# A six-stage decoder on eight cores: retention, FFN, attention, WKV and Bitnet behind the scan, with their order and overlap changed

### What does this kernel compute?

```python
x = _layernorm(x + mamba(x))                    # selective scan
x = _layernorm(x + retention(x, ctx, ctx))      # A = max(|sum_b masked|, 1) couples all sequences
x = _layernorm(x + ternary_ffn(x))              # h = relu(x W1)^2; h / rms(h) @ W2
x = _layernorm(x + attention(x))                # 16 heads, 4 kv heads, rope, causal
x = _layernorm(x + wkv(w, u, k=x, v=ctx))
x = _layernorm(x + bitnet_ffn(x))               # int8-like activations, ternary weights

def step(carry, kv_t):                          # wkv, over the 64 tokens of a sequence
    p, q, o = carry
    no = max(o, u + kt)
    A, E = exp(o - no), exp(u + kt - no)
    y = (A * p + E * vt) / (A * q + E)
    no2 = max(w + o, kt)
    A2, E2 = exp(w + o - no2), exp(kt - no2)
    return (A2 * p + E2 * vt, A2 * q + E2, no2), y
```

### What was edited?

- Semaphores between the two programs are cleared by one instruction over a range on SyncE, where four engines cleared them one by one.
- At the end of the scan's stage the last two sums come ahead of the output projections.
- GpSimd's clears for Bitnet and attention stand before retention's normalizations, those for WKV are VectorE's and lie within retention.
- In the ternary FFN the output product of a tile comes ahead of its sum of squares on TensorE; for the last tile TensorE adds up all 1024 squares, with no reduction on VectorE. Two pieces of weight rounding move to attention.
- WKV's methods are split into pieces. Half 0 starts within attention, half 1 ends within Bitnet.
- WKV's `a2` and the exponential `ex` lie in PSUM, where they were in SBUF; waits guard the banks that Bitnet shares with them.

The diff, cut to its core (arguments passed through, the old WKV methods, and the unchanged pieces that got new names are left out; `act_keys`, `act_states`, `dve_output` and `pe_result` hold the instructions of the old methods for one half):

```diff
@@ -76,12 +76,13 @@
 
 def clear_semaphores(nc, sems):
 
+    numbers = sorted(s.num for s in sems)
+    first, last = numbers[0], numbers[-1]
+    assert numbers == list(range(first, last + 1))
     with nc.Block() as block:
-        for i, engine in enumerate((block.sync, block.scalar, block.gpsimd, block.vector)):
-            @engine
-            def _(eng, mine=sems[i::4]):
-                for s in mine:
-                    eng.sem_clear(s)
+        @block.sync
+        def _(sp):
+            sp.sem_clear(range(first, last + 1))
 
 
 def skewed(eng, n, depth, work):
@@ -739,18 +740,15 @@
 
                     pe.wait_ge(scanned, SLOTS * NG - 1)
                     pe.wait_ge(back_copied, k0 + 3)
-                    for q in (0, 1):
-                        for c in range(3):
-                            project(q, c)
                     sum_half(s0 + 2)
+                    sum_half(s0 + 3)
                     pe.wait_ge(scanned, SLOTS * NG)
-                    for q in (2, 3):
+                    for q in range(QT):
                         for c in range(2):
                             project(q, c)
-                    sum_half(s0 + 3)
-                    for q in (2, 3):
+                    turn(3, bank_p)
+                    for q in range(QT):
                         project(q, 2)
-                    turn(3, bank_p)
 
                     pe.wait_ge(back_copied, k0 + 4)
@@ -1417,15 +1415,18 @@
                 nc.scalar.activation(self.yt[:, q % 2, e, :], self.sh.b[1 + q % 2][:, e * P:(e + 1) * P], ACT.Identity,
                                      scale=self.gamma[:, e:e + 1], bias=self.beta[:, e:e + 1]).then_inc(self.yt_ready, 1)
 
-    def pool(self, pool):
-
+    def pool(self, pool, clears):
+
+        pool.wait_ge(self.a_ready, 2)
+        for clear in clears:
+            clear(pool)
         pool.wait_ge(self.sh.const_ready, CONSTANTS)
         for q in range(NT):
             self.gn.inverse(pool, q)
         for q in range(NT):
             self.ln.inverse(pool, q)
 
-    def dve(self, dve):
+    def dve(self, dve, rwkv):
         nc, sc = self.nc, self.sc
         nc.vector.tensor_copy(sc[0:SEQ], self.s_acc[0:SEQ, :, 0:SEQ]).then_inc(self.sc_ready, 1)
         nc.vector.tensor_copy(sc[SEQ:P], self.s_acc[SEQ:P, :, SEQ:P]).then_inc(self.sc_ready, 1)
@@ -1446,6 +1447,7 @@
             dve.wait_ge(self.absolute, b + 2)
             nc.vector.tensor_scalar(self.a_t[r, :, r], self.a_t[r, :, r], 1.0, None, ALU.max).then_inc(self.a_ready, 1)
         self.sh.constants(dve)
+        rwkv.clear_before()
         o_of = lambda q: self.sh.a[q // 2][:, q % 2 * DM:(q % 2 + 1) * DM]
         for q in range(NT):
 
@@ -1465,6 +1467,7 @@
                 self.ln.apply(dve, norm[0], self.ln.s[:, norm[0], :])
             if add:
                 q, par = add
+                rwkv.clear_beside(q)
 
                 dve.wait_ge(self.out_ready, q + 1)
                 dve.wait_ge(self.out_in, 64)
@@ -1497,7 +1500,7 @@
     def pe(self, pe, bit):
         nc, a, b = self.nc, self.sh.a, self.sh.b
 
-        def work(turn, hidden, output):
+        def work(turn, hidden, output, mean):
             if turn:
                 q, par = turn
@@ -1521,6 +1524,23 @@
                                                 start=(k == 0), stop=(k == KD - 1))
                     if f % 4 == 3:
                         last.then_inc(self.h_ready, 1)
+            if mean and mean[0] < NT - 1:
+                q, par = mean
+
+                pe.wait_ge(self.sums_ready, q + 1)
+                if q:
+                    pe.wait_ge(self.ms_eps, q)
+                nc.tensor.matmul(b[0][:, q:q + 1], self.sums[:, par], self.sh.one[:], start=True, stop=True).then_inc(self.ms_ready, 1)
+                if q == 1:
+                    bit.quant_pe(pe, 1, a[0])
+            if output and output[0] == NT - 1:
+                q, par = output
+
+                pe.wait_ge(self.sq_ready, 2 * q + 2)
+                pe.wait_ge(self.xT_copied, NT)
+                for c in range(CH):
+                    last = nc.tensor.matmul(b[3][:, 0:1], self.sq[:, par, c * P:(c + 1) * P], self.sh.one[:], start=(c == 0), stop=(c == CH - 1))
+                last.then_inc(self.ms_ready, 1)
             if output:
                 q, par = output
 
@@ -1533,15 +1553,9 @@
                     last = nc.tensor.matmul(a[2 + par][:, 0:DM], self.h2[:, par, c * P:(c + 1) * P], self.w2[:, c, :],
                                             start=(c == 0), stop=(c == CH - 1))
                 last.then_inc(self.out_ready, 1)
-
-                pe.wait_ge(self.sums_ready, q + 1)
-                if q:
-                    pe.wait_ge(self.ms_eps, q)
-                last = nc.tensor.matmul(b[0][:, q:q + 1], self.sums[:, par], self.sh.one[:], start=True, stop=True)
-                last.then_inc(self.ms_ready, 1)
-                if q < 2:
-                    bit.quant_pe(pe, q, a[0])
-        skewed(pe, NT, 3, work)
+                if q == 0:
+                    bit.quant_pe(pe, 0, a[0])
+        skewed(pe, NT, 4, work)
 
     def act(self, act, bit):
         nc, b = self.nc, self.sh.b
@@ -1568,8 +1582,8 @@
 
                     act.wait_ge(self.h2_ready, 2 * q + half + 1)
                     nc.scalar.activation(self.sq[:, par, part], self.h2[:, par, part], ACT.Square).then_inc(self.sq_ready, 1)
-                if q < 2:
-                    bit.quant_act(act, q)
+                if q in (1, 2):
+                    bit.quant_act(act, q - 1)
         skewed(act, NT, 2, work)
 
@@ -1595,36 +1609,34 @@
                     nc.vector.tensor_tensor(self.h2[:, par, part], self.r[:, par, part], self.r[:, par, part], ALU.mult).then_inc(self.h2_ready, 1)
             if output:
                 q, par = output
+                column = b[0][:, q:q + 1] if q < NT - 1 else b[3][:, 0:1]
+
+                dve.wait_ge(self.ms_ready, q + 1)
+                nc.vector.tensor_scalar(self.ms[:, q:q + 1], column, 1.0 / HID, 2.0 ** -23, ALU.mult, ALU.add).then_inc(self.ms_eps, 1)
+            if sums and sums[0] < NT - 1:
+                q, par = sums
 
                 dve.wait_ge(self.sq_ready, 2 * q + 2)
                 if q >= 2:
                     dve.wait_ge(self.ms_ready, q - 1)
                 nc.vector.tensor_reduce(self.sums[:, par], self.sq[:, par].rearrange("p (c t) -> p t c", t=P), AX.X, ALU.add).then_inc(self.sums_ready, 1)
-            if output:
-                q, par = output
-                if q == 2:
-                    bit.quant_below(dve, 1)
-                if q == 3:
-                    bit.quant_above(dve, 1)
-
-                dve.wait_ge(self.ms_ready, q + 1)
-                nc.vector.tensor_scalar(self.ms[:, q:q + 1], b[0][:, q:q + 1], 1.0 / HID, 2.0 ** -23, ALU.mult, ALU.add).then_inc(self.ms_eps, 1)
             if norm:
                 self.ln.apply(dve, norm[0], self.ln.s[:, norm[0], :])
             if output:
+                q, par = output
 
                 dve.wait_ge(self.hr_ready, q + 1)
                 dve.wait_ge(self.out_ready, q + 1)
                 nc.vector.scalar_tensor_tensor(self.ln.s[:, q, :], a[2 + par][:, 0:DM], self.hr[:, q:q + 1], self.before.xn[:, q, :],
                                                ALU.mult, ALU.add).then_inc(self.ln.summed, 1)
                 self.ln.stats(dve, q, self.ln.s[:, q, :], self.ln.summed, q + 1)
-                if q == 0:
-                    bit.quant_scale(dve, 0, a[0])
-                    bit.quant_below(dve, 0)
-                if q == 1:
-                    bit.quant_above(dve, 0)
-                    bit.quant_scale(dve, 1, a[0])
-        skewed(dve, NT, 4, work)
+            if sums and sums[0] == 0:
+                bit.quant_scale(dve, 0, a[0])
+                bit.quant_below(dve, 0)
+                bit.quant_above(dve, 0)
+            if output and output[0] == 2:
+                bit.quant_scale(dve, 1, a[0])
+        skewed(dve, NT, 5, work)
 
 
@@ -1764,6 +1777,8 @@
                                 self.pT[rows, par, j, b * SEQ:(b + 1) * SEQ], v[rows, i % 3, (2 * j + odd) % 4, :],
                                 start=True, stop=True)
                 last.then_inc(self.pv_ready, 1)
...
+            copied(out, self.attT_ready, self.attT, lambda par: px[:, DM:] if out[0] < NT - 1 else pq[:, 0:DM], self.attT_copied)
+            if out and out[0] == NT - 2:
+                rwkv.act_keys(act, 0)
             if sco:
                 i, par = sco
 
@@ -1841,6 +1858,10 @@
                 self.ln.apply(dve, norm[0], self.ln.s[:, norm[0], :])
             if rot:
                 i, par = rot
+                if i == 2:
+                    bit.quant_below(dve, 1)
+                if i == 3:
+                    bit.quant_above(dve, 1)
 
                 dve.wait_ge(self.qkv_ready, i + 1)
                 nc.vector.tensor_tensor(self.qk[:, par, :], pv[:, 0:DM + NK], self.b_qkv[:, 0:DM + NK], ALU.add).then_inc(self.qk_biased, 1)
...
+                if i == NT - 1:
```

(201 more changed lines are left out.)

121 lines of the change are left out of this document (30 added, 91 removed).

### What did one profiled run look like?

How to read it: one execution, slowest core, us unless ns; L and a number is a source line. 1 busy time by engine, 2 the same in 40 slices (tenths; PEclk the granted TensorE clock), 3 DMA queues, 4 the chain that set the end, 5 groups by cost and what they waited for, 6 DMA issues and landing times. The chain is left out here.

```text
span 1154.6 us, 17463 instructions; the slowest of 8 cores (1147.3 to 1154.6 us)
## 1 busy us (share of the span) xinstructions
PE 993.7 (86%) x6722; PEld 738.3 (64%) x6722; DVE 938.3 (81%) x982; ACT 673.0 (58%) x1110; POOL 839.5 (73%) x502
## 2 busy tenths in 40 slices
PE   4589989999998999899989999998998967867134
PEld 1256667767776877677777767776886845745012
DVE  3289889888989898999889989988988736747976
ACT  2675686578558855975687578558765313313223
POOL 0387799789978996999799879978998813221611
PEclk9789999999999999999999999999999978879556
DMA  5400150026001401230141015001600224100000
GB/s 136 147 1 1 29 183 1 1 72 186 1 17 59 147 1 38 92 92 1 38 120 64 1 39 182 2 19 38 196 12 1 66 81 135 37 1 1 0 1 18
DMA packets 39875, 65.12 MB, mean 56 GB/s; under 512 B 21616, under 2 KB 28528, under 8 KB 35056
## 3 DMA queue, kind: packets, MB, share of 16 engines
q1 hardware_dynamic: 39792, 64.01, 18.3%
HBM read 60.07 MB, written 3.93 MB: 55 GB/s over the span
## 5 line engine op out<-in xcount | busy, mean ns | idle before, releaser
L1032 POOL TENSOR_TENSOR m_h<-m_h,m_c_b 128x1024 f32<-128x1024 f32 x255 | 598.3, 2371 | 85.5 <-DVE m_h L1134 85.3
L1134 DVE TENSOR_TENSOR_SCAN m_h<-arena,m_bu 128x1024 f32<-128x1024 f32 x256 | 570.6, 2270 | 38.9 <-PE m_bu L497 37.7
L842 ACT ACTIVATE arena<-m_delta,m_a_neg 128x504 f32<-128x504 f32 x512 | 335.0, 710 | 50.0 <-DVE m_h L1134 50.0
L497 PE MATMUL m_bu<-arena,m_duT 64*128 64x256 f32 x2048 | 273.4, 401 | 33.2 <-DVE m_h L1134 32.9
L521 PEld LDWEIGHTS m_y<-m_ident,m_h 128*128 128x128 f32 x2048 | 232.8, 143 | 72.0 <-issue 61.8
L521 PE MATMUL m_y<-m_ident,m_h 128*128 128x128 f32 x2048 | 273.9, 277 | 0.0
L497 PEld LDWEIGHTS m_bu<-arena,m_duT 64*128 64x128 f32 x2048 | 186.9, 190 | 90.1 <-DVE m_h L1134 52.6
L1051 POOL TENSOR_TENSOR arena<-m_ident,m_bT 128x1024 f32<-128x1024 f32 x32 | 61.3, 1915 | 21.0 <-ACT m_bT L911 21.0
L575 PE MATMUL m_bank_q<-m_w_in,m_xg 128*128 128x128 f32 x512 | 63.2, 277 | 2.5 <-DVE m_sz L1183 2.5
L575 PEld LDWEIGHTS m_bank_q<-m_w_in,m_xg 128*128 128x128 f32 x512 | 60.1, 193 | 3.0 <-DVE m_sz L1183 2.7
L661 PE MATMUL m_bank_q<-m_w_out,m_sz 128*128 128x256 f32 x224 | 53.0, 379 | 0.0
(11 more groups left out here) (335 smaller groups left out, 1333.6 us busy)
## 6 DMA issues: line engine op xcount, KB each, us to landing
m_c_b<-c_scr SPq DMA_DIRECT2D x32, 1024.0 KB, 6.8
m_xg<-in_xT SPq DMA_DIRECT2D x32, 128.0 KB, 3.6
m_xtok<-in_x SPq DMA_DIRECT2D x8, 512.0 KB, 7.0
m_cg<-in_cT SPq DMA_DIRECT2D x8, 512.0 KB, 5.3
w_ternary<-m_tern_w SPq DMA_DIRECT2D x8, 256.0 KB, 3.5
t_w<-w_ternary SPq DMA_DIRECT2D x2, 1024.0 KB, 8.3
m_w_in<-in_w_in SPq DMA_DIRECT2D x2, 512.0 KB, 6.2
m_tern_w<-in_w_fc SPq DMA_DIRECT2D x4, 256.0 KB, 3.3
```

The source lines that it names most:

```text
L497: last = nc.tensor.matmul(out, duT[rows, k % 3, tau, :], diag[rows, (4 * j + nq) % DIAG_RING, tau], start=True, stop=True)
L842: nc.scalar.activation(dA[:, block_no % DA_RING, :, n, :, 1:], by_tile(delta[:, k % DELTA_RING, :])[:, :, :, 1:], ACT.Exp, scale=a_neg[:, ...
L1032: nc.gpsimd.tensor_tensor(h[:, s % H_RING], h[:, s % H_RING], c_b[:, nq].rearrange("p n (h b t) -> p h b n t", h=2, t=P)[:, half], ALU.mul ...
L1134: nc.vector.tensor_tensor_scan(h[:, s % H_RING].rearrange("p b n t -> p (b n t)"), dA[:, block_no % DA_RING, half * 2:half * 2 + 2].rearra ...
```

### How long did it take before?

| | before |
|---|---|
| time, median of 3 runs | 1163.27 us (1156.9 to 1164.24) |
| the profiled execution's own time | 1156.43 us |
| its span on the slowest core | 1154.6 us |
| TensorE busy | 993.7 us (86%) |
| VectorE busy | 938.3 us (81%) |
| ScalarE busy | 673.0 us (58%) |
| GpSimd busy | 839.5 us (73%) |
| mean granted clock of TensorE, cores | 0.927 to 0.934 |

### What was predicted before the run?

VectorE and its round trips to other engines were taken to set the pace in the last 213 us. Terms of 0.5 + 1.5 + 5 + 4 + 4 + 5 + 3 - 3 = 20, taken as 23 from 1163.27, gave 1140 us, range 1130 to 1151.

### Faster or slower?

The edit saved 1.5% of the run time.

| | before | after |
|---|---|---|
| time, median | 1160.09 us (1154.46 to 1164.24, 4 runs) | 1139.32 us (1139.08 to 1145.5, 4 runs) |
| ratio of the times | | 0.9851, 95% interval 0.9824 to 0.9879 |
| span of the profiled execution, slowest core | 1154.6 us (core 1) | 1137.3 us (core 3) |
| VectorE busy | 938.3 us | 929.5 us |
| GpSimd busy | 839.5 us | 830.3 us |

The change makes the kernel 1.5% faster. By the ratio that is 17.3 us; the two medians lie 20.8 apart, as the four runs before spread over 10 us, so the reduction is known only as some 17 to 21 us.

A forecast was written before the change was run, and what follows sets the result against it.

The forecast's parts named there:

- quieter neighbours: Behind the scan: up to 5 us more on top of the sum of 20, of which the forecast of 23 us took part.
- Semaphores cleared by one range instruction: At the semaphore clear: VectorE's wait of 2.64 us falls to about 1, so 1.5 us go.
- reordered end of the scan: End of the scan's stage, where the last projections are reordered: about 0.5 us gained.
- Buffer clears taken away from GpSimd at the end of retention: Retention's last normalization: 5.92 us beside GpSimd's clears, 0.41 elsewhere, so some 5 us go.
- The FFN's output products ahead of the sums on TensorE: First FFN: TensorE waited 2.74 us for sums; with fewer waits at its queue's head, 4 us gained.
- WKV's first decays in attention's idle time: Attention, VectorE idle 25 of 60 us: decays of about 4 us run in the wait for its last output.
- The last values of WKV in Bitnet's first round trip: Head of Bitnet, VectorE idle 5.5 of 21 us: of about 7 us of values, 5 can be hidden.
- WKV's two operands in PSUM: WKV, slowed by GpSimd: 3 us come back of the roughly 6 lost that way.
- Costs: Behind the scan, 3 us: 1.5 for weight rounding in attention, about 1 for VectorE's clears, 0.5 for waits on shared banks.

### Why was the prediction right in the sum and wrong in its steps?

The kernel got faster because VectorE and TensorE wait less in the last 210 us, in six places of 1 to 4 us each (below), and because Bitnet's last two tiles met a higher clock of TensorE. Of the parts that were undone alone the overlap of WKV's second half with Bitnet cost most: without it the kernel took 1145.66 us against 1139.32. VectorE's idle time in the two stages rose from 13.2 to 19.4 us at the same 59 us of work; of the 6.5 us that the stages grew, 3.8 are the hidden round trips and 2.7 the clock.

The forecast was 1140 us and the time 1139.32. That they agree within 1 us is luck. The base of 1163.27 us was the median of three runs, 3 to 6 us above the medians of more runs of the same kernel (1157.5 to 1160.1). From it 23 us were subtracted: a sum of 20, close to what came, and 3 for "quieter neighbours", for which no run shows a term. Measured were 17.3 us by the ratio and 20.8 by the medians. The traces allow both: behind the scan a core takes 191.4 us after and took 205.8 or 210.9 before, and the end of the scan gave 0.6 more, so the gain is 15 us for one kind of core and 20 for the other.

- **Semaphores cleared by one range instruction, forecast 1.5 us.** Right: VectorE's wait went from 2.64 to 0.80 us, so 1.8. The reordered end of the scan was put at 0.5 and gave 0.6: from VectorE's last product there to the last addition of scores, the mean of the cores went from 24.1 to 23.5 us.
- **Buffer clears taken away from GpSimd at the end of retention, forecast 5 us. This step failed in size.** It took the 5.92 us that the last normalization lasted on one core for every core's. Four of eight cores were hit in that execution, the other four took 0.47 us there. On a hit core the stall of 5.5 us grew to 7.5 in the FFN, as TensorE's clock fell to 0.63 of full speed, and attention was 3.0 shorter. The time of the kernel is its slowest core's: with the clears moved alone it fell by 3.2 us (0.9972, interval 0.9956 to 0.9987). The Trainium skill, page "SBUF — State Buffer", section "Who interferes with whom", says that a `tensor_scalar` of VectorE can enter a mode that takes a port pair shared with GpSimd, and that whoever issues first holds the pair for its whole instruction while the other blocks. The trace agrees that it blocks, and differs in the length: 5.92 us against 0.96 for the longest single clear, as all ten went first. The same section of the Trainium skill also says that an operation with two SBUF inputs contends with a GpSimd instruction that reads SBUF, not with one that only writes it. The trace agrees: on core 0 the squares, two SBUF inputs each, ran at 0.67 and 0.69 us beside the clears.
- **The FFN's output products ahead of the sums on TensorE, forecast 4 us.** Right for the stage: with this order put on top of the moved clears, retention and FFN fell from 59.3 to 55.5 us, so 3.8. The 3.8 also hold the 3.6 us of weight rounding that left this stage on VectorE, which the forecast had only as a cost in attention; no run separates the two.
- **WKV's first decays in attention's idle time, forecast 4 us. This step was wrong by a factor of three.** With half 0 begun behind attention, attention and WKV took 86.9 us against 85.7, so 1.2. The 25 idle microseconds of attention were read as room, but they are round trips in which something else is under way: the key transposes stood 1.1 us in front of the product that VectorE waited for, and VectorE's decays in front of the sum, so attention grew by 2.1.
- **The last values of WKV in Bitnet's first round trip, forecast 5 us. Right in mechanism, too high in size.** Without this overlap WKV and Bitnet took 79.0 us against 72.5. Of the 6.5, 3.8 lie where the moved work was: 2.1 of idle time at the end of WKV and 1.5 in Bitnet's head, where the forecast had all 5. The other 2.7 lie in Bitnet's last tiles, where TensorE's products of the third tile took 1.89 us and not 3.57. In two more kernels that had this overlap (WKV's operands in SBUF, or half 0 behind attention) Bitnet was 2.1 us longer, without that clock. Against the kernel before, the last tiles took 24.2 us (core 0) and not 25.8. A gain of the clock was no term of the forecast, and why just this kernel was granted it stays open.
- **WKV's two operands in PSUM, forecast 3 us.** Right: with them back in SBUF WKV's stretch was 2.8 us longer, and with them in PSUM but no overlap 2.8 shorter. The time moved by 4.8 us in the first case, as Bitnet's TensorE then fell into a stretch of lower clock. A product took 0.68 us with one operand in PSUM and 1.66 with both in SBUF, beside a subtraction of GpSimd's. By the same section of the Trainium skill, an operation with at most one SBUF input, outside the two-port modes, does not contend with GpSimd, and the trace agrees. Left out of the sum was that half 0's decays now lie clear of GpSimd's work in WKV, whose first subtraction starts behind them: the product with w went from 1.18 to 0.60 us each and the first scan from a mean of 1.77 to 1.27.
- **Costs, 3 us.** Too high: the rounding moved to attention cost nothing (60.5 against 60.7 us), nor did the clears on VectorE (retention 23.4 to 24.0 us against 24.0). What was paid, 2.1 us of attention, was the overlap's.

With all but the overlap and PSUM the kernel took 1148.23 us (0.9930), and the last two brought 8.9 more, of which 1 to 2 are the clock in Bitnet's last tiles.

### What carries over to other kernels?

Read a stall on every core before it is put into a sum: a collision can hit half of them, and only the slowest counts. Idle time of a bound engine can be filled if the work put there is not in front of what that engine waits for, on any engine: the values of half 1 stood behind Bitnet's products, the keys of half 0 in front of attention's. Where an edit moves later stages in time, cut its gain by stage and look at the granted clock of each: 2.7 of the 6.5 us here lay in a stretch that held nothing of what was moved. Two engines that slow each other at the same memory can be parted by a place in PSUM (2.8 us here) or by a wait that keeps one behind the other.

### What did the runs show of the hardware?

- One normalization of 256 columns, 0.41 us by itself, took 5.92 us beside ten clears of GpSimd on four cores, and 0.47 on the other four, with starts that agree within 0.01 us on the two cores compared. It ended 0.15 us behind the last of the ten, where the longest single one took 0.96.
- TensorE's granted clock can differ in a stage whose own instructions are the same. Bitnet took 49.0 us in the changed kernel and 51.1 and 51.2 in two kernels with the same Bitnet, on all cores alike, with one group of eight products at 1.89, 3.57 and 3.17 us. With the clears moved alone, seven cores took 60.7 us for attention at a granted clock of 0.75 and one took 55.8 at 0.87. Steps of 2 us or more in a stage that the edit does not touch were met in three of six runs.
- The start of the stages behind the scan spreads over the cores by 7 us (the scan's end lay between 937.4 and 944.8 us before, 936.5 and 943.7 after), against the 17 to 21 us that the change brought.
